# Second attention: probabilities times values in one block of 512 columns every second slot, in place of 256 columns in every slot

### What does this kernel compute?

```python
def _L1_xattn_ref(q, k, v, Wq, bq, Wk, bk, Wv, bv, Wo, bo):
    NUM_HEADS = 16
    ...
    scale = D ** (-0.5)
    attn = jax.nn.softmax(jnp.einsum('bhqd,bhkd->bhqk', qh, kh) * scale, axis=-1)
    out = jnp.einsum('bhqk,bhkd->bhqd', attn, vh)
    out = out.transpose(0, 2, 1, 3).reshape(B, Nq, C)
    return out @ Wo.T + bo
x = x + _L1_xattn_ref(_layernorm(x, axis=-1), ctx_1024, ctx_1024, ...)
```

### What does the change do?

A batch of `weigh` (two key tiles, two heads) was done in two halves of 256 query columns, one in each slot; now it is done whole, 512 columns, in every second slot, and the other slot has none. The last batch of a unit, with one key tile, was whole before. The total of columns is the same; the number of matmul instructions and weight loads for these products halves.

```diff
@@ -1367,7 +1367,6 @@
     BATCHES = -(-KT // 2)
     SB, PB, ACC = 3, 7, 7
     M_BANK = SB
-    HALF = BANK // 2
     assert KT < SLOTS and QB_BEFORE <= KT - 1 and 2 * (BATCHES - 1) + LAG >= SLOTS and LAG % 2 == 0
@@ -1584,9 +1583,7 @@
                 behind = slot - SCORES_AT - LAG
                 if behind >= 0:
                     wu, step = behind // SLOTS, behind % SLOTS
-                    if step // 2 < BATCHES - 1:
-                        weigh(wu, step // 2, HALF * (step % 2), HALF)
-                    elif step % 2 == 0:
+                    if step % 2 == 0:
                         weigh(wu, step // 2, 0, BANK)
             turn_output(UNITS - 1)
```

### What did one profiled run look like?

One profiled execution on the slowest core, in us unless ns is written; L12 is line 12 of the kernel. 1 busy time (PEld: TensorE's weight loads), 2 busy tenths in 40 slices (PEclk: granted clock), 3 DMA queues, 4 the chain that ended last, 5 costly groups with the idle time before them and its releaser, 6 DMA issues. The chain is left out here.

```text
span 1553.9 us, 31556 instructions
## 1 busy us (share of the span) xinstructions
PE 1421.9 (92%) x12549; PEld 611.4 (39%) x12549; DVE 1236.6 (80%) x1683; ACT 1074.0 (69%) x1888; POOL 80.9 (5%) x158
## 2 busy tenths in 40 slices
PE   7999999599756689999999999999999999999956
PEld 3667768344544422222222222322222222223224
DVE  5666565644657699999999999999999999998035
ACT  1312111222445459999999999999999999999931
POOL 0000000300122400000000000000000000000010
PEclk9999999699989979999999999999999999999976
DMA  7822400011000010000000000000000000000000
GB/s 243 281 85 89 165 0 1 27 35 47 26 22 24 0 21 1 2 2 1 1 2 1 1 1 2 1 1 1 1 2 1 2 1 2 2 2 1 2 1 14
DMA packets 31740, 43.51 MB, mean 28 GB/s; under 512 B 4469, under 2 KB 27834, under 8 KB 30714
## 3 DMA queue, kind: packets, MB, share of 16 engines
q1 hardware_dynamic: 31610, 41.69, 8.0%
HBM read 41.16 MB, written 0.52 MB: 27 GB/s over the span
## 5 line engine op out<-in xcount | busy, mean ns | idle before, releaser
L1616 ACT ACTIVATE x_probs<-banks 128x512 f32<-128x512 f32 (+1 forms) x1632 | 876.3, 630 | 30.1 <-PE banks L1517 24.6
L1658 DVE TENSOR_REDUCE x_cmax<-banks 128x2 f32<-128x986 f32 x780 | 859.4, 1176 | 11.4 <-PE banks L1532 9.9
L1550 PE MATMUL banks<-x_probs,v_nat 128*9 128x256 f32 x6464 | 511.4, 383 | 2.9 <-ACT x_probs L1616 0.9
L1517 PE MATMUL banks<-x_qb,kT 64*128 64x512 bf16 (+1 forms) x1632 | 323.9, 379 | 3.7 <-ACT x_probs L1616 3.7
L1532 PE MATMUL banks<-kT,x_qa 64*128 64x493 bf16 x1560 | 300.5, 382 | 6.0 <-DVE x_cmax L1658 5.3
L1532 PEld LDWEIGHTS banks<-kT,x_qa 64*128 64x128 bf16 x1560 | 75.1, 93 | 338.5 <-DVE x_cmax L1658 264.3
L1517 PEld LDWEIGHTS banks<-x_qb,kT 64*128 64x128 bf16 (+1 forms) x1632 | 144.1, 94 | 99.9 <-ACT x_probs L1616 45.2
L1550 PEld LDWEIGHTS banks<-x_probs,v_nat 128*9 128x9 f32 x6464 | 96.9, 88 | 206.5 <-issue 180.1
L496 ACT ACTIVATE a_pr<-a_ms,a_nmax 128x6404 f32<-128x6404 f32 x8 | 45.1, 5643 | 148.4 <-DVE a_nmax L393 148.4
L420 DVE COPY a_pT<-banks 128x512 f32<-128x512 f32 (+1 forms) x104 | 69.0, 670 | 57.7 <-PE banks L305 57.7
L326 PE MATMUL banks<-a_pT,a_ctx 128*128 128x128 f32 (+1 forms) x816 | 109.7, 278 | 4.7 <-DVE a_pT L420 4.7
(11 more groups left out here) (235 smaller groups left out, 924.9 us busy)
## 6 DMA issues: line engine op xcount, KB each, us to landing
a_ms<-in_fside_1xSxS_dram SPq DMA_DIRECT2D x6, 3202.0 KB, 10.4
a_ms<-in_fside_1xSxS_dram SPq DMA_DIRECT2D x10, 512.0 KB, 4.4
a_chunk<-in_ctx_dram SPq DMA_DIRECT2D x12, 256.0 KB, 3.6
p_chunk<-in_ctx_dram SPq DMA_DIRECT2D x12, 256.0 KB, 2.8
a_ms<-in_fside_1xSxS_dram SPq DMA_DIRECT2D x1, 1154.0 KB, 7.9
m_w<-in_L_ffn_w_gate_dram SPq DMA_DIRECT2D x16, 64.0 KB, 1.8
m_w<-in_L_ffn_w_up_dram SPq DMA_DIRECT2D x16, 64.0 KB, 1.9
m_w<-in_L_ffn_w_down_dram SPq DMA_DIRECT2D x16, 64.0 KB, 1.9
```

What stands on the lines that cost most here:

```text
L1517: pe.matmul(bank[0:rows, :], kT[half, pair_of(u), kt * P:kt * P + rows], qb[half, u % 2, :], start=True, stop=True).then_inc(ring_ready, 1)
L1550: mm = pe.matmul(ps[ACC][at:at + HD + 1, first:first + n], vn[0:rows, kt, 2 * pair_of(u) + h, :], probs[0:rows, (u * KT + kt) % PB, h, fir ...
L1616: nc.scalar.activation(probs[0:rows, tile % PB, h, :], bank_of(item)[0:rows, :], ACT.Exp).then_inc(ring_done, 1)
L1658: nc.vector.tensor_reduce(cmax[:, u % 2, job // PIECES, job % PIECES, :], big[:, M_BANK + 2 * (n % 2):M_BANK + 2 * (n % 2) + 2, 0:PN], AX_ ...
```

### How fast was the old version?

| what | value |
|---|---|
| time, median of 3 runs | 1555.5 us (1555.05 to 1556.83) |
| profiled execution, its own time | 1555.71 us |
| profiled execution, span | 1553.9 us |
| PE (TensorE) busy | 1421.9 us, 92% |
| DVE (VectorE) busy | 1236.6 us, 80% |
| ACT (ScalarE) busy | 1074.0 us, 69% |
| second attention's exponentials, ACT | x1632, 876.3 us busy |
| its maxima, DVE | x780, 859.4 us busy |
| its probabilities times values, PE | x6464, 511.4 us busy |

### What was predicted before the run?

It took a loop through TensorE and ScalarE, with three score banks, to bound the changed kernel in place of VectorE: +141 us for longer pairs, -9 us for turned blocks and copies, so +132 us, 1687 us, range 1645 to 1715.

### What happened to the run time?

Change in run time: +9.1%.

The changed kernel takes 1697.12 us (median, 1695.85 to 1701.14), the kernel before 1555.28 us in the same comparison: a ratio of 1.0914, 95% interval [1.0893, 1.0936], 141.8 us more. The profiled execution took 1695.85 us with a span of 1694.1 us.

A forecast was written before the change was run, and what follows sets the result against it.

The forecast's parts named there:

- What sets the pace before: Second attention's loop: VectorE reduces one piece per slot, 1.12 us, 8.8 us idle in 700; TensorE's savings buy nothing.
- The loop and its length: Whole product, scores, exponential, freed bank of three: 2.57 us for two slots against 2.16; VectorE idles some 0.4 per pair.
- The rival in which the ring covers the product: Long pair only from the output's copy on ScalarE at the unit's end; 1547 us; chances 0.03 faster, 0.03 same.
- How many pairs: Of 26 pairs per unit, 23 longer by 0.41 us, over 15 units: +141 us.
- the deduction of 9 us: About 0.6 us per unit of turned blocks and ScalarE copies vanishes in the new gaps: -9 us, an estimate.

### Why was the prediction right, and what its sum left out?

**The main cause.** The change makes the kernel 141.8 us slower (1555.3 to 1697.1 us) because TensorE now stays away from the scores for 0.98 us in one go, and the scores have a ring of only three PSUM banks. TensorE goes through slots; each holds maximum blocks, which VectorE reduces, and scores, which ScalarE turns into probabilities, and every second slot now holds a whole product of probabilities and values. A score must wait for the bank that the exponential of an earlier score frees, and so product, score, exponential and freed bank form a loop of 2.58 us for a pair of slots, where VectorE's reductions of the maxima need 2.18. With five banks and the same whole products the kernel took 1550.5 us; with three banks again, and nothing else changed, 1703.1 us (in both, one of the two maximum blocks of a slot is left out to make room for the banks).

**What sets the pace before: right in the main.** The prediction said that VectorE sets it, that TensorE waits for it in each slot, and that what TensorE saves buys nothing. Before, VectorE was idle for 8.8 of 700 us. TensorE's waits for it in that stretch (total us, times, longest us):

```profile
PEld banks L1532 <- DVE x_cmax L1658: 207.8, 468, 0.9
```

These are 468 waits in 623 slots, so three slots of four rather than each. After, weight loads for these products halved (x6464 and 96.9 us to x3264 and 49.2 us over the whole kernel) and no time came of it. The Trainium skill, Perfetto Trace Analysis, section Optimizing Tensor Performance, Matmuls, holds larger matmuls to be more efficient than smaller ones, when possible: for TensorE's own weight loads this trace agrees, but the kernel got slower by 9.1%.

**The loop and its length: right.** The prediction read 2.57 us off the one pair per unit whose product was already whole in the kernel before. After the change a plain pair takes 2.58: product 0.98, maximum block to scores 0.21, to the exponential 0.42, to the score that waited for its bank 0.65, to the next product 0.32. VectorE idles 0.30 us in it, where some 0.4 was forecast. That it is a loop and not just late maxima was shown by moving the second score of each slot behind the product: the pair fell to 2.37 us and the kernel to 1644.2 us. That the time away from scores is what feeds it was shown by cutting the product into 384 and 128 columns in place of two halves: 0.21 us less away than with the whole product, 0.21 us less per pair, 1617.9 us.

**The rival in which the ring covers the product: did not happen.** The prediction gave it 1547 us, on the ground that the long pair at a unit's end might be long only because of the copy of the output that falls into it. Plain pairs with no such copy take 2.58 us just the same. Five banks cover the product and three do not; four were not tried.

**How many pairs, and the deduction of 9 us: near in size.** The prediction counted, per unit, 23 pairs longer by 0.41 us, 9.4 us, and took off 0.6 us on the guess that the turned blocks (TensorE's transposes of queries and output) and ScalarE's copies would vanish in the new gaps: 8.8 us. A unit took 58.58 us before and takes 67.57 after, 8.99 us more. Of its 26 pairs 24 are longer, by 9.2 us in all; the one that was already whole stays at 2.57 us, and the one with the slot that has no scores is shorter, 1.71 us after 1.94. The turned blocks vanished only in part: the three pairs that hold one took 2.74, 2.75 and 2.64 us before, 1.59 above three plain pairs of 2.18, and take 2.90, 3.07 and 3.07 after, 1.30 above three of 2.58. That is 0.3 us, half of the deduction. Another 0.3 us came from two slots near VectorE's closing reduction of a unit, which took 1.18 and 1.31 us before where a plain slot took 1.09, while the pairs about that reduction take 2.58 after like any other; the prediction did not name these.

**TensorE's clock: left out of the sum.** From 570 us to the end of the 15 units it was at the 2.4 GHz level but for two falls to the 1.2 GHz level of about 3 us; the two units that held them took 69.06 us where the others took 67.57, 3 us in all. Before, there was no such fall in the units, nor was there one with five banks or with the product cut into 384 and 128 columns; with the second score moved five units had one, and with three banks and one maximum block eight. Each came at a unit's end, close behind its last product; why it comes in some units and not in others is not shown.

**What remains.** The prediction said 1687 us (1645 to 1715), 10 us below the measured 1697.1. Some 2 us are the 8.99 in place of 8.83 us per unit and 3 us the clock; the other 5 us were not traced to a cause. Without the deduction the sum would be 1696.5 us, within 1 us of the measured time, but that is luck: it would have a unit longer by 9.4 us, which it is not.

### What carries over to other kernels?

When a kernel's engine is asked to do work in larger pieces, look for the longest time that it then stays away from what feeds another engine, and add up the loop through the ring of buffers between them: here it had to be shorter than the period of the engine that sets the pace, or the ring needed more buffers. The sum of busy times does not show it; a single place in the old trace where the larger piece already occurs does, step by step. Waits of two engines for each other, about once each per turn, were its mark in the new trace; the Trainium skill, Perfetto Trace Analysis, section Optimization Strategy, tells the same of a gap that repeats on the engine that should be saturated: it can mean too few buffers. Here that gap was 0.30 us of VectorE in every pair, and two more banks closed it.

### What did the runs show of the hardware that was not expected?

Leaving out one of the two maximum blocks of a slot did not shorten the loop: 2.58 us with three banks, with both blocks and with one alike, where up to 0.21 us less had been thought possible. From the maximum block to the next product of an even slot 0.52 us passed with one block (1002.37 to 1002.89, five banks) and 0.53 us with both (1030.93 to 1031.46, before): the two blocks, which use different halves of the rows, take no more of TensorE's time than one. Of a product, 128 columns cost 0.21 us (0.98 us for 512 less 0.77 for 384), so 512 columns account for 0.84 of the 0.98; the other 0.14 us come with each product. A half, which took 0.55 us (1034.03 to 1034.58, before), has 0.42 for its columns and 0.13 on top, and a part of 128 columns, which took 0.34 (1021.60 to 1021.94), has 0.21 and 0.13: nearly the same. The Trainium skill, TensorEngine Tiling (Array Packing), section Key Properties, says that a change of tiling mode drains TensorE; a fixed part about a product packed in column groups agrees with it, but no run here separates the drain from the weight loads.
